# Routed token rows carry their destination and gate, and experts scatter gated answers into token order

### What is the reference?

```python
x = _layernorm(x + attn0(x));  x = _layernorm(x + ffn0(x))
x = _layernorm(x + attn1(x));  x = _layernorm(x + ffn1(x))

# ffn0 (ffn1 is alike: gates are a softmax over all experts, K=2, E=8, C=640)
logits = xf @ gate_w + gate_b
top_l, top_i = jax.lax.top_k(logits, K)
gates = jax.nn.softmax(top_l, axis=-1)
fe = top_i.reshape(-1)
oh = jax.nn.one_hot(fe, E, dtype=jnp.int32)
pos = (jnp.cumsum(oh, axis=0) * oh).sum(-1) - 1
valid = pos < C
buf = jnp.zeros((E, C, D)).at[fe, pos].set(xf[tok], mode='drop')
h = jax.nn.gelu(jnp.einsum('ecd,edh->ech', buf, w1) + b1[:, None, :], approximate=False)
y = jnp.einsum('ech,ehd->ecd', h, w2) + b2[:, None, :]
rows = y[fe, jnp.minimum(pos, C - 1)] * (fg * valid)[:, None]
out = jnp.zeros_like(xf).at[tok].add(rows)
```

### What does the change do?

- A row that route sends to a slot grows from 256 numbers to 265 (layer 0) or 262 (layer 1): behind the token come, for each of its K choices, the expert's number plus one, the row in token order that its answer belongs to, and the gate.
- experts reads these with its slots, works out on VectorE which choice is its own, multiplies the answer and the bias by the gate, and sends each tile of 128 answers from GpSimd with an indirect DMA to row token * K + choice. Empty slots name a row out of bounds and are dropped.
- answers is now T * K rows in token order, filled with zeros in attend (12 + 8 DMAs of 1 MB beside the 13 that fill the slots).
- The combine stages load a unit's answers with one dense DMA from the sync queue, and add K blocks of 128x1024 to the residual, without gates.
- The stored gates and indices and their arithmetic go; the loops over units in route and combine are written out.

```diff
-ROUTERS = ({"E": 64, "K": 3, "C": 128}, {"E": 8, "K": 2, "C": 640})
+ROUTERS = ({"E": 64, "K": 3, "C": 128, "ROW": D + 9}, {"E": 8, "K": 2, "C": 640, "ROW": D + 6})
+FILL = MROWS * max(rt["ROW"] for rt in ROUTERS)
...
# attend: sync queue
+            def fill_answers(r, n):
+
+                dst = dram[f"answers{r}"].rearrange("(n p m) d -> n p (m d)", p=P, m=MROWS)
+                sp.dma_start(dst[n], c["zero"][:, 0:MROWS * D]).then_inc(filled, 16)
...
                     step(j * NBUF + p, p)
+                    fill_answers(0, 3 * j + p)
                     if p < 2:
                         fill(0, 2 * j + p)
+                        fill_answers(1, 2 * j + p)
                     else:
                         fill(1, j)
...
# route: vector
                 then(dve.tensor_copy(topf[:], topi[:]))
+                d.did(dve.tensor_scalar(y[p][:, :, D:D + K], topf[:, :, 0:K], 1.0, None, ALU.add))
+                d.did(dve.tensor_scalar(y[p][:, :, D + K:D + 2 * K], c[f"home{layer}"][:], float(u * CH * K), None,
+                                        ALU.add))
+                if layer:
+                    d.did(dve.tensor_copy(y[p][:, :, D + 2 * K:D + 3 * K], top[:, :, 0:K]))
...
+            def gates(u, p):
+
+                dve.wait_ge(exp_done, u + 1)
+                then(dve.tensor_reduce(sm[:], ex[:], AX.X, ALU.add))
+                then(dve.reciprocal(sm[:], sm[:]))
+                then(dve.tensor_tensor(y[p][:, :, D + 2 * K:D + 3 * K], ex[:],
+                                       sm[:].unsqueeze(2).to_broadcast([P, NT, K]), ALU.mult))
...
-                y = choose(u)
-                slots(y, u, p)
+                choose(u, p)
+                if not layer:
+                    gates(u, p)
+                slots(u, p)
                 if one:
                     scale(u + 1, *one)
-                gates(y, u)
...
# experts: sync queue
-                sp.wait_ge(y_ready, 2 + TL * (e + 1))
+                hold(sp, y_ready, 2 + TL * (e + 1))
                 if more:
                     ew.load_second(sp, e + NBUF, p)
-                dst = dram[f"answers{layer}"].rearrange("(e n q) d -> e q n d", e=E, q=P)[e]
-                sp.dma_start(dst, ys[p % 2][:]).then_inc(stored[p % 2], 16)
...
# experts: gpsimd
+                for i in range(TL):
+                    hold(pool, y_ready, 2 + TL * e + i + 1)
+                    pool.indirect_dma_start(
+                        dram[f"answers{layer}"], bass.IndirectOffsetOnAxis(ap=back[p % 2][:, i:i + 1], axis=0),
+                        ys[p % 2][:, i, :], None, bounds_check=T * K - 1, oob_is_err=False)\
+                        .then_inc(stored[p % 2], 16)
...
# experts: vector
+            def note(e, n, t, p, j, i):
+                meta = xs[p][:, i, D:D + 3 * K]
+                dve.wait_ge(x_in[p], 16 * (j + 1))
+                dve.tensor_scalar(mine[t][:], meta[:, 0:K], c[f"named{layer}"][:, bass.ds(e, 1)], None,
+                                  ALU.is_equal).then_inc(noted, 1)
+                dve.wait_ge(noted, 5 * n + 1)
+                dve.tensor_tensor(kept[t][:], meta[:, K:3 * K].rearrange("q (a k) -> q a k", a=2),
+                                  mine[t][:].unsqueeze(1).to_broadcast([P, 2, K]), ALU.mult).then_inc(noted, 1)
+                dve.wait_ge(noted, 5 * n + 2)
+                dve.tensor_reduce(own[t][:], kept[t][:], AX.X, ALU.add).then_inc(noted, 1)
+                dve.wait_ge(noted, 5 * n + 3)
+                dve.wait_ge(w2_in[p], 32 * (j + 1))
+                if i == 0:
+
+                    dve.wait_ge(stored[p % 2], 16 * TL * (NBUF // 2 * j + p // 2))
+                dve.tensor_scalar(bias[t][:], b2[p][:], own[t][:, 1:2], None, ALU.mult).then_inc(noted, 1)
+                dve.tensor_scalar(back[p % 2][:, i:i + 1], own[t][:, 0:1], BIG, None, ALU.add).then_inc(noted, 1)
+
             def answer(n, t, p, j, i):
                 dve.wait_ge(y_done, n + 1)
...
-                dve.tensor_tensor(ys[p % 2][:, i, :], ps_y[t][:], b2[p][:], ALU.add).then_inc(y_ready, 1)
+                dve.wait_ge(noted, 5 * n + 5)
+                dve.scalar_tensor_tensor(out=ys[p % 2][:, i, :], in0=ps_y[t][:], scalar=own[t][:, 1:2],
+                                         in1=bias[t][:], op0=ALU.mult, op1=ALU.add).then_inc(y_ready, 1)
...
# combine (combine_and_project alike, with K=3)
+                src = dram["answers1"].rearrange("(b x n q k) d -> b x q n k d", b=B, x=2, q=P, k=K)
+                sp.dma_start(ans[p][:], src[b, p]).then_inc(x_in[p], 16)
...
-                    for i in range(NT):
-                        for k in range(K):
-                            pool.indirect_dma_start(
-                                ans[p][:, i, k, :], None, dram["answers1"],
-                                bass.IndirectOffsetOnAxis(ap=gi[p][:, i, k:k + 1], axis=0))\
-                                .then_inc(gathered[p], 16)
...
-                    for k in range(K):
-                        for i in range(NT):
-                            ins = dve.scalar_tensor_tensor(out=xr[p][:, i, :], in0=ans[p][:, i, k, :],
-                                                           scalar=gate[:, u, i, k:k + 1], in1=xr[p][:, i, :],
-                                                           op0=ALU.mult, op1=ALU.add)
...
+                    dve.wait_ge(x_in[p], 32 * (b + 1))
+                    for k in range(K - 1):
+                        own_by.did(dve.tensor_tensor(xr[p][:], xr[p][:], ans[p][:, :, k, :], ALU.add))
+                        own_by.wait()
+                    dve.tensor_tensor(xr[p][:], xr[p][:], ans[p][:, :, K - 1, :], ALU.add).then_inc(summed, 1)
```

More of the change, by code:

```diff
@@ L327, in attend @@
     NLOAD = (HALVES + 1) * len(TERMS) + 1
-    PIECES = [rt["E"] * rt["C"] * D // (P * FILL) for rt in ROUTERS]
+    PIECES = [rt["E"] * rt["C"] // (P * MROWS) for rt in ROUTERS]
+    BACK = [T * rt["K"] // (P * MROWS) for rt in ROUTERS]
     assert PIECES == [2 * ((N - 1) // NBUF - 1), (N - 1) // NBUF]
+    assert BACK == [3 * ((N - 1) // NBUF - 1), 2 * ((N - 1) // NBUF - 1)]
     with ExitStack() as ctx:
@@ L1011, in prefetch, with route @@
             self.load_second(sp, p, p)
-def route(nc, c, w, ew, ins, dram, x_dram, gidx, gate, layer):
+def route(nc, c, w, ew, ins, dram, x_dram, layer):
     rt = ROUTERS[layer]
@@ L1026, in route @@
         res = st.sb("res", [P, NT, D])
-        y = [st.sb(f"y{p}", [P, NT, D]) for p in range(2)]
+        y = [st.sb(f"y{p}", [P, NT, rt["ROW"]]) for p in range(2)]
         gw = st.sb("gw", [P, DT, E])
@@ L1080, in store @@
                 dst = dram[f"normed{layer}"].rearrange("(b x n q) d -> b x q n d", b=B, x=2, q=P)
-                sp.dma_start(dst[b, p], y[p][:]).then_inc(stored[p], 16)
+                sp.dma_start(dst[b, p], y[p][:, :, 0:D]).then_inc(stored[p], 16)
             for p in range(2):
@@ L1093, in _ @@
             ew.prefetch(sp)
-            with sp.Fori(0, B - 1) as b:
+            for b in range(B - 1):
                 for p in range(2):
@@ L1108, in steps @@
             first()
-            with eng.Fori(0, B - 1) as b:
+            for b in range(B - 1):
                 for p in range(2):
@@ L1246, in _ @@
         def _(dve):
-            NY = 32 if layer == 0 else 29
+            chosen_by = Done(dve, chose)
             def moments(u, p, b):
@@ L1268, in scale, with then, choose @@
                 assert d.n + 2 * NT == NORM_OPS
[L1270 to L1276, removed]
+            def then(ins):
+                chosen_by.did(ins)
+                chosen_by.wait()
+            def choose(u, p):
+                d = chosen_by
                 dve.wait_ge(logit_done, u + 1)
@@ L1332, in slots @@
                 dve.tensor_copy(sidx[p][:], slot[:]).then_inc(sidx_ready, 1)
[L1334 to L1352, removed]
             def first():
@@ L1384, in experts @@
         st = Stage(nc, ctx, f"e{layer}")
-        xs = [st.sb(f"xs{p}", [P, TL, D]) for p in range(NBUF)]
+        xs = [st.sb(f"xs{p}", [P, TL, rt["ROW"]]) for p in range(NBUF)]
         xT = [st.sb(f"xT{t}", [P, DT, P]) for t in range(2)]
@@ L1388, in experts @@
         ys = [st.sb(f"ys{p}", [P, TL, D]) for p in range(2)]
+        mine = [st.sb(f"mine{t}", [P, K]) for t in range(2)]
+        kept = [st.sb(f"kept{t}", [P, 2, K]) for t in range(2)]
+        own = [st.sb(f"own{t}", [P, 2]) for t in range(2)]
+        bias = [st.sb(f"bias{t}", [P, D]) for t in range(2)]
+        back = [st.sb(f"back{p}", [P, TL], I32) for p in range(2)]
         ps_x = st.ps("ps_x", [P, DT, P])
@@ L1446, in _, with step @@
                 step(E - NBUF + p, p, more=False)
+        @block.gpsimd
+        def _(pool):
+            def step(e, p, j, first, last=False):
+                for i in range(TL):
[4 more added lines that the diff above has]
+                        .then_inc(stored[p % 2], 16)
+            steps(pool, step)
             for p in range(2):
-                sp.wait_ge(stored[p], 16 * (E // 2 + 1))
```

(88 more changed lines are left out.)

54 lines of the change are left out of this document (20 added, 34 removed).

### What did one profiled run look like?

How to read it: one execution, slowest core, us unless ns; L and a number is a source line. 1 busy time by engine, 2 the same in 40 slices (tenths; PEclk the granted TensorE clock), 3 DMA queues, 4 the chain that set the end, 5 groups by cost and what they waited for, 6 DMA issues and landing times. The chain is left out here.

```text
span 2582.5 us, 41550 instructions
## 1 busy us (share of the span) xinstructions
PE 2029.4 (79%) x12816; PEld 1388.9 (54%) x12816; DVE 1127.6 (44%) x2891; ACT 796.8 (31%) x1634; POOL 510.3 (20%) x585
## 2 busy tenths in 40 slices
PE   7769999999955469999995764699998665999910
PEld 4423333333334369999994332355554554999910
DVE  3358787787638701111111886244443571111145
ACT  3315555555622123333331444000001221333310
POOL 3311111111106610000002773000000362000053
PEclk9959999999977689999998776555555676999955
DMA  5774455555155179999995798999992523320067
GB/s 177 232 96 74 96 104 106 108 107 96 21 158 173 58 240 343 344 346 345 344 342 170 218 253 242 150 151 133 135 133 66 185 78 122 111 89 33 21 142 128
DMA packets 400684, 417.69 MB, mean 162 GB/s; under 512 B 95742, under 2 KB 347828, under 8 KB 398912
## 3 DMA queue, kind: packets, MB, share of 16 engines
q1 hardware_dynamic: 385216, 384.67, 57.4%
q0 software_dynamic: 15360, 31.51, 6.2%
HBM read 302.53 MB, written 123.73 MB: 165 GB/s over the span
## 5 line engine op out<-in xcount | busy, mean ns | idle before, releaser
L1482 PE MATMUL e_ps_h<-e_xT,ew_w 128*128 128x128 f32 x3328 | 392.3, 277 | 0.0
L597 ACT ACTIVATE a_prob<-a_ps 128x1024 f32<-128x1024 f32 (+3 forms) x384 | 301.5, 810 | 291.3 <-PE a_ps L521 290.1
L1506 ACT ACTIVATE e_hT<-e_ps_h,ew_b 128x128 f32<-128x128 f32 x832 | 237.0, 368 | 499.0 <-PE e_ps_h L1482 499.0
L1482 PEld LDWEIGHTS e_ps_h<-e_xT,ew_w 128*128 128x128 f32 x3328 | 383.9, 194 | 0.1
L1458 PE MATMUL e_ps_y<-ew_w,e_hT 128*128 128x256 f32 x1664 | 376.0, 379 | 0.0
L1524 DVE TENSOR_TENSOR e_ys<-e_ps_y,ew_b 128x256 f32<-128x256 f32 x104 | 44.2, 425 | 666.4 <-PE e_ps_y L1458 666.4
L1458 PEld LDWEIGHTS e_ps_y<-ew_w,e_hT 128*128 128x128 f32 x1664 | 308.4, 190 | 37.7
L629 DVE TENSOR_REDUCE a_mpart<-a_ps 128x1 f32<-128x512 f32 (+3 forms) x432 | 271.4, 666 | 47.8 <-PE a_ps L512 28.2
L509 PE MATMUL a_ps<-a_kop,a_qop 96*128 96x512 bf16 (+3 forms) x768 | 249.7, 347 | 48.8 <-DMA a_val<-s_values 28.6
L509 PEld LDWEIGHTS a_ps<-a_kop,a_qop 96*128 96x128 bf16 x768 | 76.3, 99 | 257.7 <-DVE a_mpart L629 150.9
L521 PE MATMUL a_ps<-a_qop,a_kop 98*128 98x512 bf16 (+3 forms) x768 | 186.8, 332 | 16.8 <-issue 13.4
(11 more groups left out here) (182 smaller groups left out, 2467.7 us busy)
## 6 DMA issues: line engine op xcount, KB each, us to landing
ew_w<-w SPq DMA_DIRECT2D x144, 1024.0 KB, 8.1
s_slots<-c_zero SPq DMA_DIRECT2D x13, 1024.0 KB, 8.7
a_qop<-s_qparts SPq DMA_DIRECT2D x192, 64.0 KB, 4.3
a_kop<-s_kparts SPq DMA_DIRECT2D x96, 128.0 KB, 4.8
l_qop<-s_qparts SPq DMA_DIRECT2D x96, 128.0 KB, 7.3
l_kop<-s_kparts SPq DMA_DIRECT2D x96, 128.0 KB, 7.7
ew_b<-b SPq DMA_DIRECT2D x72, 128.0 KB, 8.0
s_values<-p_vpad SPq DMA_DIRECT2D x32, 256.0 KB, 3.6
```

The costliest lines, as they stand in the source:

```text
L597: act.activation(prob[:, n % 4, 2 * u:2 * u + 2, 0:w], ps_2[u][:, :, 0:w], ACT.Exp, scale=DK ** -0.5).then_inc(exped, 1)
L1482: mm = pe.matmul(ps_h[t][f // 4][:, f % 4, :], w1[p][:, k, f * P:(f + 1) * P], xT[t][:, k, :], start=(k == 0), stop=(k == DT - 1))
L1506: act.activation(hT[t][:, f, :], ps_h[t][f // 4][:, f % 4, :], ACT.Gelu, bias=b1[:, e, f:f + 1]).then_inc(gelu_done, 1)
```

### What were the times without the change?

| | |
|---|---|
| time, median of 3 runs | 2582.6 us (2581.77 to 2587.18) |
| span of the profiled execution | 2582.5 us |
| PE (TensorE matmul) busy | 2029.4 us, 79% |
| DVE (VectorE) busy | 1127.6 us, 44% |
| ACT (ScalarE) busy | 796.8 us, 31% |
| POOL (GpSimd) busy | 510.3 us, 20% |
| moved by DMA | 417.69 MB, mean 162 GB/s |

### What happened to the run time?

The edit saved 2.7% of the run time.

The changed kernel takes 2513.2 us (median of 4 runs, 2511.2 to 2516.5) against 2583.2 us for the kernel before beside it: a ratio of 0.9729, 95% interval 0.9715 to 0.9743, so 70 us less.

A forecast was written before the change was run, and what follows sets the result against it. The prediction took gathers to bound the combine stages, by VectorE's waits, GpSimd's issuing and held DMA engines. From 2583 us it took 40 (last combine) and 30 (combine_and_project), added 12 of costs: 2525 us, between 2495 and 2562.

The forecast's parts named there:

- The last combine, forecast as 120 us cut to 80: Last combine: without waits for gathers and their issuing, 8 us a unit, 10 first load, 5 drain; gain 40 us.
- combine_and_project, forecast as 30 us less: combine_and_project: 10 us from the first unit's gathers, 27 us less DMA holding, 7 of it lost to the other chain.
- the first unit's gathers: Start of combine_and_project: the first unit no longer waits for 12 gathers at 1.3 us, saving 10 us.
- gathers also hold the DMA engines: combine_and_project: gathers took 65 us of all sixteen engines against 38 us at 332 GB/s; 27 us less, 7 lost.
- Merged additions, forecast as perhaps 1 us a unit: Last combine: fewer, longer additions save perhaps 1 us of VectorE's about 7.5 us a unit.
- The costs, forecast as 12 us: Added time: 4 us in layer 0's route, 5 us for zeros in attend, 3 us for two last scatters.
- Route 0 was to lose 4 us: Layer 0's route: row entries and gates precede slot numbers, about 1 us a unit, half hidden behind scatters; 4 us.
- The 20 MB of zeros: Attend: 20 MB more of zeros may hold up small row transfers, costing 5 us.
- The last scatters of each expert stage: Ends of the expert stages: two last scatters have to land, costing 3 us together.
- Expert stages unchanged: Expert stages keep their length: TensorE fills 455 of 455 us, and scattered answers are no dearer than stored ones.
- The way to be slower that was named: Layer 0's experts turn DMA-bound by short scattered rows, zeros delay attend's rows: 103 us, 2616 us; slower had chance 0.07.

### Why was the prediction right, and where its reasons were not?

The forecast was 2525 us, 58 us less than before, within 2495 to 2562. Measured were 2513.2 us, 70 us less. The main cause is that GpSimd no longer issues indirect gathers for the two combine stages: 96 in the stage that combines and projects, 64 in the last one, at about 0.98 us each and 0.30 us of gap, while VectorE waits for the answers. With gathers put back beside the dense loads, every index out of bounds so that almost nothing was moved, the kernel took 2574.9 us, 62 us above the changed one's 2513.2. A smaller part, about 12 us in each of the two stages, is that in the kernel before the last rows arrived late (below).

- **The last combine, forecast as 120 us cut to 80.** Right in mechanism and size: 116.7 us became 73.6. The forecast took 8 us a unit, 10 us for the first load and 5 us to drain. The trace has 8.0 us a unit (the stores of the eight units are issued 55.9 us apart, first to last), 6.7 us from the first load to the first addition, and 3.4 us from the last store's issue to the end. With the empty gathers the stage took 104.5 us, with half as many 80.7 us: four gathers a unit hide behind VectorE's work, eight do not.
- **combine_and_project, forecast as 30 us less.** The size was nearly right (34.0 us), but two thirds of it stood on a cause that does not hold as it was meant, so the near hit is in part luck. 10 us were to come from the first unit's gathers: the first addition begins 8.5 us after the stage's first load where it began 17.8 us after, so 9.3 us. The other 20 us were to come from the DMA engines, which the gathers had held for 65 us against 38 for dense loads. The step that failed is this price for "gathers also hold the DMA engines". With 1 MB more to load for each unit (25 us of all engines at 332 GB/s) the stage grew by only 3.7 us. With gathers put back that read token-ordered rows and hold the engines for 39 us, no longer than dense loads, it grew by 21.5 us, and with empty gathers beside the dense loads by 26.7 us. The DMA engines' time was read as the limit. The limit was GpSimd's program order: an index copy, twelve gathers and four subtractions for each unit, one after the other. Before the change its gathers took 94.5 us with 33.1 us of gaps, its subtractions 40.1 us and its waits for ScalarE 41.0 us, 209 us of the 214 from 1396 to 1610. Until the last gather was issued, at 1557.7 us, those waits came to only 7.3 us, so GpSimd ran almost without a pause:

```profile
L1741 POOL DMA_INDIRECT m_ans<-s_answers,m_gi x96 | 94.5, 984 | 33.1 <-issue 26.5 <-POOL m_gi L1737 6.3 <-DVE m_xr L1845 0.3
L1753 POOL TENSOR_TENSOR m_part<-m_rest,m_part 128x512 bf16<-128x512 f32 x32 | 40.1, 1283 | 41.0 <-ACT m_part L1813 40.9
```

  After it, GpSimd waits 138.0 us for ScalarE in the same 214 us. VectorE, busy for 149 of 190 us, is now the busiest engine, and 10.6 us more of work on it, with the additions in small pieces, made the stage 7.8 us longer:

```profile
L1744 POOL TENSOR_TENSOR m_part<-m_rest,m_part 128x512 bf16<-128x512 f32 x32 | 46.7, 1487 | 138.0 <-ACT m_part L1800 138.0
```

- **Where DMA did count.** With the gathers put back in token order, the two stages stayed 12.5 and 11.8 us shorter than before the change. In the kernel before, VectorE began to add the last unit 13.2 us after GpSimd had issued the last gather (14.7 us in the last combine, where the dense load of the residual was late as well); with token-ordered rows it began 1.9 us after (2.4 us). The forecast had no term for late rows. It is the DMA side of the gathers after all, as a delay at the end of each stage and not as a full queue throughout, and it is part of why the 20 us above came out nearly right. In the last combine the kernel before needed 5.0 us of all engines for its first 1.57 MB of gathers and 15.7 us for 1.64 MB later on. What grows in between is the share of dropped choices, which all named answer row 0; whether that repeated row is the cause no run tried. Rows 64 or 96 apart made no difference.
- **Merged additions, forecast as perhaps 1 us a unit in the last combine.** With the additions cut back to 128x256 the last combine took 79.4 instead of 73.6 us, 0.7 us a unit, and combine_and_project 197.4 instead of 189.6. So the merging is worth 5.8 and 7.8 us, and what is left of the gain, 37.3 of 43.1 us and 26.2 of 34.0 us, came with the gathers' going.
- **The costs, forecast as 12 us.** Route 0 was to lose 4 us; with the first expert tile it took 0.6 us less, in a stretch that lies between 201.5 and 205.4 us in seven profiles with the change. The 20 MB of zeros were to cost 5 us; route 0 began 736.2 us after the start before and at 735.1 to 740.1 us in seven profiles with the zeros, so at most some 4 us, within the spread. The last scatters of each expert stage were to cost 3 us until they landed and are the term that was too small: from the last answer to the first load of the next stage it took 3.4 us before and 10.2 after in layer 0, 4.2 and 7.6 in layer 1, so 10.2 us in all, the same in all seven profiles. It is not the landing. The last scatter of layer 0 was issued at 1390.97 us, GpSimd's wait for it passed at 1393.3, and the dense store before the change landed 1.7 us after its issue. What is new is a DRAIN of GpSimd at the barrier that ends the stage: 5.29 us from 1393.5 in layer 0 and 3.32 us from 2432.1 in layer 1, where it took 0.03 us before and was over long before the stage's end. That is 8.6 of the 10.2 us, and a term that the forecast had left out. GpSimd's DRAIN at that barrier (ns; first and last start in us), before and after:

```profile
L1383 POOLq DRAIN  x2: 34/34/34, 922.3 to 2162.6; - x2
```

```profile
L1381 POOLq DRAIN  x2: 3318/4304/5290, 1393.5 to 2432.1; - x2
```

- **Expert stages unchanged.** Right: 452.8 and 452.9 us from first to last answer in layer 0, with TensorE full, and 20 us of all DMA engines for 63 scatters. The way to be slower that was named, experts bound by DMA and zeros that delay the rows of attend, did not show.

Put together over the profiled executions, 73.1 us apart, the two combine stages gave 77.1 us, the stage ends took 10.2 us, and the rest (6.2 us less, 4.9 of it in a stretch that spreads over 8 us) is no effect that these runs can tell.

The Trainium skill, in DMA: Bandwidth & Descriptors (section SWDGE vs HWDGE vs iDMA), says that descriptors for DMAs issued from GpSimd are computed by software on its cores, while the sync queue's come from dedicated hardware with a faster setup. The trace agrees: GpSimd was taken for 1.30 us by 128 rows, and the sync queue for 0.50 to 0.91 us (median 0.78) by a dense load of 1 MB. Rows out of bounds took GpSimd as long as real ones, 1.03 us against 0.98.

### What carries over to other kernels?

Count an indirect DMA by what it takes of GpSimd's program order (here 1.3 us for 128 rows, moved or dropped), add what else GpSimd does for the unit, and compare that with the unit's period before looking at bytes. A gather on the consumer's path can be turned into a scatter on the producer's when the producer is bound elsewhere: here 104 scatters went under TensorE's expert stages for nothing but 10 us at the stages' ends, and those 10 us are mostly GpSimd's DRAIN at the barrier (0.083 us for each scatter). A high DMA share (0.80 to 0.90 here) says that transfers are in flight, not that they limit; give the stage more to load and see whether it grows. And look at the last unit of a stage by itself: from issue to use it took 13 us before the change and 2 us with other rows, which no average over the stage shows.

### What did the runs show of the hardware?

An addition of 128x1024 with both inputs in SBUF took 1.225 us alone, but 1.81 us in the mean where GpSimd's subtractions ran beside it. VectorE and GpSimd in combine_and_project of the changed kernel (start, us):

```profile
1443.12 4.05 DVE L1830 TENSOR_TENSOR m_xr<-m_xr,m_ans 128x1024 f32<-128x1024 f32 x2
1447.20 1.23 DVE L1832 TENSOR_TENSOR m_xr<-m_xr,m_ans 128x1024 f32<-128x1024 f32 x1
```

```profile
1439.97 6.12 POOL L1744 TENSOR_TENSOR m_part<-m_rest,m_part 128x512 bf16<-128x512 f32 x4 [48.02 <-ACT m_part L1800]
```

The four subtractions end at 1446.1; the third addition, behind them, has its 1.23 us again. The Trainium skill, in SBUF — State Buffer (section Who interferes with whom), says that a VectorE instruction with two SBUF inputs contends with a GpSimd instruction that reads SBUF; this trace agrees, at 4.05 us for two additions against 2.48 us for the two of the first unit. With the merged additions VectorE spent 38.8 us on them in this stage, where 24 at 1.225 us would be 29.4; in pieces of 128x256 they took 49.6 us in the otherwise same kernel, and 42.2 us before the change.

Gathers of 8.39 MB held all engines for 27 us from rows in token order, 27 us from rows 64 apart, and 63 us in the kernel before, whose indices repeat one row for each dropped choice; in layer 1 that is about two thirds of the choices, since route's scatters moved 2.88 of 8.39 MB. Gathers of 12.59 MB held them for 39 us in token order and 65 us before.

GpSimd's DRAIN at the barrier that ends a stage takes time by the number of indirect DMAs issued in it, although the waits for them have passed: 5.29 us after the 64 scatters of answers in layer 0, 3.32 us after the 40 in layer 1, and in both kernels 7.91 and 5.28 us after the 96 and 64 scatters of route. That is 0.083 us each. The kernel before showed it already in its route stages:

```profile
L1020 POOLq DRAIN  x2: 5282/6596/7911, 914.2 to 2157.1; - x2
```
